# Embedding in blocks of 512 rows, late items and adjacency, and a fifth direct group

## What was changed

The embedding is loaded in 25 blocks of 512 rows (the last of 256) into eight slots, each for two tiles; a partition holds four rows in a block, and tile and table rows are laid out accordingly. Before, there were 49 loads of 256 rows into eight slots of one tile. A fifth direct group takes a row slot, so the staging slots fall from eight to seven; the direct entries are now 13, 20, 27, 34 and 41. Of the items only the 72 columns of the first round are loaded and turned into indices at the start; the other 792 columns are loaded by GpSimd's queue at group 14 and turned into indices by VectorE in steps 18, 20 and 22 of the main loop. Of the adjacency, sets 0 and 1 are loaded among the tiles (with blocks 9 to 14), and the third only when the last tile's store has landed.

```diff
--- before.py
+++ after.py
@@ -28,20 +28,25 @@
 LINEAR = 640
 PART = LINEAR // 2
 TABLE_TILE = 256
-TABLE_SLOTS = 8
+EMB_SLOTS = 8
+EMB_BLOCKS = 25
+STAGE_SLOTS = 7
 TABLE_TILES = -(-VOCAB // TABLE_TILE)
 TABLE_ROWS = TABLE_TILES * TABLE_TILE
 COPIES = TABLE_ROWS - VOCAB
 SPLIT_AT = 20
-ADJ_FROM = 10
+ADJ_FROM = 9
 BANK = 512
-DIRECT, DIRECT_AT, DIRECT_STEP = 4, 13, 7
+DIRECT, DIRECT_AT, DIRECT_STEP = 5, 13, 7
 ENTRIES = TABLE_TILES + DIRECT
 WARM = 8
 COLUMNS = 2 * (FULL_ROUNDS + 1) * BODY
+EARLY = 2 * BODY
+REST_AT = 14
+REST_STEPS = (18, 20, 22)
 
 assert BODY % ROW_SLOTS == 0 and BODY % (X_SLOTS * AGG_BANKS) == 0 and BODY % (TRIO * ADJ_SLOTS) == 0
-assert DIRECT + TABLE_SLOTS <= ROW_SLOTS
+assert DIRECT + STAGE_SLOTS <= ROW_SLOTS
 assert BODY % TAIL_SLOTS == 0 and GROUPS % 2 == 0 and LAST % 2 == 0 and ROW_SLOTS % 2 == 0
 
 
@@ -128,7 +133,7 @@
         ones = sbuf("ones", [128, 128])
         spread = sbuf("spread", [128, 2, 128])
         ident = sbuf("ident", [128, 128])
-        emb_rows = sbuf("emb_rows", [128, TABLE_SLOTS, 2, HIDDEN])
+        emb_rows = sbuf("emb_rows", [128, EMB_SLOTS, 4, HIDDEN])
         rows = sbuf("rows", [128, ROW_SLOTS, 2, ROW])
         rz = sbuf("rz", [128, TAIL_SLOTS, 2, 2 * HIDDEN])
         new = sbuf("new", [128, TAIL_SLOTS, 2, HIDDEN])
@@ -158,7 +163,7 @@
         w_low_ready = sem("w_low_ready")
         banks_marked = sem("banks_marked")
         zeroed = sem("zeroed")
-        emb_loaded = [sem(f"emb_loaded{s}") for s in range(TABLE_SLOTS)]
+        emb_loaded = [sem(f"emb_loaded{s}") for s in range(EMB_SLOTS)]
         ident_loaded = sem("ident_loaded")
         emb_transposed = sem("emb_transposed")
         w_tab_high_ready = sem("w_tab_high_ready")
@@ -168,7 +173,7 @@
         state_copied = sem("state_copied")
         linear_done = sem("linear_done")
         row_ready = sem("row_ready")
-        row_stored = [sem(f"row_stored{s}") for s in range(TABLE_SLOTS)]
+        row_stored = [sem(f"row_stored{s}") for s in range(STAGE_SLOTS)]
         lane_ready = sem("lane_ready")
         limit_ready = sem("limit_ready")
         wrap_ready = sem("wrap_ready")
@@ -192,8 +197,16 @@
         result_ready = sem("result_ready")
         result_stored = [sem(f"result_stored{s}") for s in range(2)]
 
-        emb_v = emb.rearrange("(t p r) h -> t p r h", p=128, r=2)
-        table_v = table.rearrange("(t p r) h -> t p r h", p=128, r=2)
+        def block_rows(source, d):
+            low, high = 2 * d * TABLE_TILE, min(2 * (d + 1) * TABLE_TILE, TABLE_ROWS)
+            return source[low:high, :].rearrange("(p r) h -> p r h", p=128)
+
+        def emb_of(t):
+            return emb_rows[:, t // 2 % EMB_SLOTS, 2 * (t % 2):2 * (t % 2) + 2, :]
+
+        def table_of(t):
+            return block_rows(table, t // 2)[:, 2 * (t % 2):2 * (t % 2) + 2, :]
+
 
         def halves(pair, low, high):
             return pair[0:HALF, :].rearrange("p (q c) -> p q c", q=2)[:, :, low:high]
@@ -206,12 +219,14 @@
 
         @block.sync
         def _(sp):
-            def load_emb(t):
-                s, r = t % TABLE_SLOTS, t // TABLE_SLOTS
+            def load_emb(d):
+                s, r = d % EMB_SLOTS, d // EMB_SLOTS
                 if r > 0:
-                    sp.wait_ge(state_copied, t - TABLE_SLOTS + 1)
-                    sp.wait_ge(emb_transposed, entry_of(t - TABLE_SLOTS) + 1)
-                sp.dma_start(emb_rows[:, s, :, :], emb_v[t]).then_inc(emb_loaded[s], 16)
+                    free = 2 * (d - EMB_SLOTS) + 1
+                    sp.wait_ge(state_copied, free + 1)
+                    sp.wait_ge(emb_transposed, entry_of(free) + 1)
+                n = min(2, TABLE_TILES - 2 * d) * 2
+                sp.dma_start(emb_rows[:, s, 0:n, :], block_rows(emb, d)).then_inc(emb_loaded[s], 16)
 
             def load_block(r, s, half, b):
                 slot = (s // TRIO) % ADJ_SLOTS
@@ -229,14 +244,17 @@
             load_emb(0)
             sp.dma_start(ident[:, :], identity).then_inc(ident_loaded, 16)
             sp.dma_start(spread[:, :, :], b_agg).then_inc(spread_loaded, 16)
-            for t in range(1, TABLE_TILES):
-                load_emb(t)
-                if t == ADJ_FROM:
+            for d in range(1, EMB_BLOCKS):
+                load_emb(d)
+                if d == ADJ_FROM:
                     sp.wait_ge(zeroed, 2)
-                k = t - ADJ_FROM
-                if 0 <= k < 6 * ADJ_SLOTS:
-                    load_block(0, k // 6 * TRIO, k % 6 // 3, k % 3)
-
+                k = d - ADJ_FROM
+                if 0 <= k < 6:
+                    load_block(0, 0, k // 3, k % 3)
+                    load_block(0, TRIO, k // 3, k % 3)
+            sp.wait_ge(row_stored[(TABLE_TILES - 1) % STAGE_SLOTS],
+                       16 * len(range((TABLE_TILES - 1) % STAGE_SLOTS, TABLE_TILES, STAGE_SLOTS)))
+            load_adj(0, 2 * TRIO)
 
             def step(r, s):
                 if s % TRIO == 0:
@@ -260,7 +278,7 @@
             pool.iota(lane[:, :], [[0, 1]], base=0, channel_multiplier=1).then_inc(lane_ready, 1)
             pool.memset(adj[:, :, :, :, :], 0.0).then_inc(zeroed, 1)
             pool.memset(result[:, :, :, :], 0.0).then_inc(zeroed, 1)
-            pool.dma_start(item[:, :], items).then_inc(items_loaded, 16)
+            pool.dma_start(item[:, 0:EARLY], items[:, 0:EARLY]).then_inc(items_loaded, 16)
 
             def load_index(r, s):
                 pool.tensor_copy(near_index[:, s // ROW_SLOTS, :],
@@ -277,8 +295,8 @@
                         out=rows[:, g, q, H_AT:ROW], out_offset=None, in_=emb,
                         in_offset=bass.IndirectOffsetOnAxis(ap=near_index[:, 0, 2 * g + q:2 * g + q + 1], axis=0),
                     ).then_inc(rows_loaded[g], 16)
-            for s in range(TABLE_SLOTS):
-                pool.wait_ge(row_stored[s], 16 * len(range(s, TABLE_TILES, TABLE_SLOTS)))
+            for s in range(STAGE_SLOTS):
+                pool.wait_ge(row_stored[s], 16 * len(range(s, TABLE_TILES, STAGE_SLOTS)))
 
 
             def step(r, s):
@@ -288,6 +306,7 @@
                     pool.wait_ge(diff_ready, r * (BODY // 2) + (s - ROW_SLOTS) // 2 + 1)
                 part = s // ROW_SLOTS
                 if s % ROW_SLOTS == 0:
+                    pool.wait_ge(index_ready, 1 if is_first(r) else 2)
                     load_index(r, s)
                     pool.wait_ge(near_index_ready, r * (BODY // ROW_SLOTS) + part + 1)
                 pool.sem_inc(gathers_begun, 1)
@@ -298,6 +317,8 @@
                         out=rows[:, slot, q, :], out_offset=None, in_=table,
                         in_offset=bass.IndirectOffsetOnAxis(ap=near_index[:, part, at:at + 1], axis=0),
                     ).then_inc(rows_loaded[slot], 16)
+                if is_first(r) and s == REST_AT:
+                    pool.dma_start(item[:, EARLY:COLUMNS], items[:, EARLY:COLUMNS]).then_inc(items_loaded, 16)
 
             over_groups(pool, step)
 
@@ -315,14 +336,14 @@
             def transpose_emb(i):
                 g, t = direct_at(i), tile_at(i)
                 if g is None:
-                    pe.wait_ge(emb_loaded[t % TABLE_SLOTS], 16 * (t // TABLE_SLOTS + 1))
+                    pe.wait_ge(emb_loaded[t // 2 % EMB_SLOTS], 16 * (t // 2 // EMB_SLOTS + 1))
                 else:
                     pe.wait_ge(rows_loaded[g], 32)
                 if i >= 2:
                     pe.wait_ge(emb_split, i - 1)
                 at = (i % 2) * BANK
                 for n in range(2):
-                    source = emb_rows[:, t % TABLE_SLOTS, n, :] if g is None else rows[:, g, n, H_AT:ROW]
+                    source = emb_of(t)[:, n, :] if g is None else rows[:, g, n, H_AT:ROW]
                     last = nc.tensor.transpose(agg_ps[:, at + n * 128:at + (n + 1) * 128], source, ident[:, :])
                 last.then_inc(emb_transposed, 1)
 
@@ -438,10 +459,10 @@
             nc.scalar.activation(w_tab_high[:, :], w_tab_sb[:, :], ACT.Copy).then_inc(w_tab_high_ready, 1)
 
             def store_rows(t):
-                s = t % TABLE_SLOTS
+                s = t % STAGE_SLOTS
                 act.wait_ge(row_ready, 2 * (entry_of(t) + 1))
                 act.wait_ge(state_copied, t + 1)
-                act.dma_start(table_v[t], rows[:, DIRECT + s, :, :]).then_inc(row_stored[s], 16)
+                act.dma_start(table_of(t), rows[:, DIRECT + s, :, :]).then_inc(row_stored[s], 16)
 
             for i in range(ENTRIES):
                 at = (i % 2) * BANK
@@ -452,10 +473,10 @@
                     .then_inc(emb_high_ready, 1)
                 if direct_at(i) is None:
                     t = tile_at(i)
-                    s = t % TABLE_SLOTS
-                    if t >= TABLE_SLOTS:
-                        act.wait_ge(row_stored[s], 16 * (t // TABLE_SLOTS))
-                    nc.scalar.activation(rows[:, DIRECT + s, :, H_AT:ROW], emb_rows[:, s, :, :], ACT.Copy)\
+                    s = t % STAGE_SLOTS
+                    if t >= STAGE_SLOTS:
```

(37 more changed lines are left out.)

## What the kernel has to compute

```python
hidden = emb[items]                                  # 2048 x 50 x 128
input_in  = A[:, :, :50] @ (hidden @ w_in.T + b_in) + b_iah
input_out = A[:, :, 50:] @ (hidden @ w_out.T + b_out) + b_oah
gi = concatenate([input_in, input_out], axis=2) @ w_ih.T + b_ih
gh = hidden @ w_hh.T + b_hh
resetgate = sigmoid(i_r + h_r)                       # i_*, h_*: thirds of gi, gh
inputgate = sigmoid(i_i + h_i)
newgate = tanh(i_n + resetgate * h_n)
out = newgate + inputgate * (hidden - newgate)
```

## The kernel as it stood

| | before |
|---|---|
| time, median of 3 (lowest to highest) | 1417.91 us (1417.68 to 1418.42) |
| profiled execution, its own time | 1418.83 us |
| its span in the trace | 1417.0 us |
| TensorE busy | 1397.9 us (99%) |
| VectorE busy | 1121.2 us (79%) |
| ScalarE busy | 1008.3 us (71%) |
| GpSimd busy | 845.7 us (60%) |
| mean DMA rate over the span | 334 GB/s |

### One profiled run, no edit

The page is one execution under the profiler, slowest core; times in us unless marked ns, Lnnn a source line. Parts: engine busy times, 40 slices in busy tenths (PEclk is TensorE's granted clock), DMA queues, the critical chain, the costliest instruction groups (busy, mean ns, idle before and its releaser), DMA issues.

```text
span 1417.0 us, 29688 instructions
## 1 busy us (share of the span) xinstructions
PE 1397.9 (99%) x8968; PEld 1394.2 (98%) x8968; DVE 1121.2 (79%) x2014; ACT 1008.3 (71%) x2157; POOL 845.7 (60%) x863
## 2 busy tenths in 40 slices
PE   8998999999999999999999999999999999999998
PEld 8998999999999999999999999999999999999998
DVE  7995778777777777877877877877877877877877
ACT  3333777777777777777777777777777777777776
POOL 4002766666666666666666666666666666666660
PEclk9999999999999999999999999999999999999999
DMA  9998999999999999999999999999999999999993
GB/s 327 412 413 323 350 371 331 345 336 334 338 337 332 340 329 326 347 330 332 340 339 336 333 335 335 334 340 331 332 338 335 336 333 328 336 340 334 335 341 111
DMA packets 166951, 473.62 MB, mean 334 GB/s; under 512 B 31232, under 2 KB 81984, under 8 KB 166912
## 3 DMA queue, kind: packets, MB, share of 16 engines
q0 software_dynamic: 65296, 320.31, 65.8%
q1 hardware_dynamic: 93856, 113.04, 24.7%
q10 hardware_dynamic: 7760, 39.78, 6.9%
HBM read 380.73 MB, written 92.27 MB: 334 GB/s over the span
## 4 chain that ended last, share of the span: by engine, by line
PE 96%; DMA 2%; DVE 1%; issue 0%; ACT 0%; SPq 0%; POOL 0%; DVEq 0%; POOLq 0%
PE gate_ps L405 60%; PE agg_ps L388 29%; PE gate_ps L339 6%; DMA emb_rows<-emb 1%; PE agg_ps L326 1%; DMA table<-rows 1%; DMA spread<-b_agg 0%; DVE rows L549 0%; DMA rows<-table,near_index 0%; PE gate_ps L311 0%; DVE diff L616 0%; DVE result L622 0%; DVE clamped L581 0%; DVE new L597 0%; DVE diff L609 0%
## 5 line engine op out<-in xcount | busy, mean ns | idle before, releaser
L297 POOL DMA_INDIRECT rows<-table,near_index x812 | 824.4, 1015 | 501.4 <-issue 217.0
L405 PE MATMUL gate_ps<-w_high,x_high 128*125 128x384 f32 x1640 | 595.5, 363 | 1.1 <-ACT gate_ps L480 1.1
L405 PE MATMUL gate_ps<-w_high,x_low 128*125 128x384 f32 x1640 | 555.0, 338 | 0.0
L405 PE MATMUL gate_ps<-w_low,x_high 128*125 128x384 f32 x1640 | 552.9, 337 | 0.0
L388 PE MATMUL agg_ps<-adj,rows 125*128 125x150 f32 x3280 | 486.7, 291 | 5.3 <-DMA rows<-table,near_index 5.3
L388 PEld LDWEIGHTS agg_ps<-adj,rows 125*128 125x128 f32 x3280 | 464.8, 190 | 5.7 <-DMA rows<-table,near_index 5.7
L472 ACT ACTIVATE x_high<-agg_ps 128x500 fp32r<-128x500 f32 x410 | 243.6, 594 | 172.2 <-PE agg_ps L388 169.7
L490 ACT ACTIVATE rz<-gate_ps 125x512 f32<-125x512 f32 x410 | 244.8, 597 | 148.1 <-PE gate_ps L405 146.9
L597 DVE TENSOR_TENSOR new<-rz,rows 125x256 f32<-125x256 f32 x410 | 174.6, 426 | 194.6 <-ACT rz L490 184.3
L589 DVE TENSOR_TENSOR x_low<-agg_ps,x_high 128x500 fp32r<-128x500 f32 x410 | 279.0, 680 | 52.9 <-ACT x_high L472 12.1
L405 PEld LDWEIGHTS gate_ps<-w_high,x_high 128*125 128x125 f32 x1640 | 305.6, 186 | 1.4 <-DVE x_low L589 1.4
(11 more groups left out here) (41 smaller groups left out, 444.8 us busy)
## 6 DMA issues: line engine op xcount, KB each, us to landing
out<-result SPq DMA_DIRECT2D x205, 256.0 KB
adj<-adjacency SPq DMA_DIRECT2D x548, 75.0 KB
table<-rows ACTq DMA_DIRECT2D x49, 768.0 KB, 7.8
rows<-table,near_index POOLq DMA_INDIRECT x812, 6.3
adj<-adjacency SPq DMA_DIRECT2D x274, 37.5 KB
emb_rows<-emb SPq DMA_DIRECT2D x49, 128.0 KB, 8.7
item<-items POOLq DMA_DIRECT2D x1, 432.0 KB, 6.2
w_all<-w_ih ACTq DMA_DIRECT2D x1, 384.0 KB, 4.3
```

The costliest lines, as they stand in the source:

```text
L297: pool.indirect_dma_start(out=rows[:, slot, q, :], out_offset=None, in_=table, in_offset=bass.IndirectOffsetOnAxis(ap=near_index[:, part, ...
L405: last = nc.tensor.matmul(pair[0:HALF, q * BANK:q * BANK + GATES * HIDDEN], x[:, x_slot, 2 * n + q, 0:HALF], w[:, n, :], start=False, stop ...
```

## Timing with the edit

New time over old: 0.9945, so faster.

The changed kernel took 1410.36 us (median of six runs, 1409.66 to 1412.33) against 1418.16 us (1417.42 to 1418.93) for the kernel before, run beside it: a ratio of 0.9945, 95% interval 0.9935 to 0.9956, or 7.8 us less. The profiled execution took 1410.37 us, with a span of 1408.2 us.

A forecast was written before the change was run, and what follows sets the result against it. TensorE and the DMA engines were both taken as full in the table stage, later work as TensorE's own. Terms -2.5 + 1.95 - 3.1 - 1.5 + 1 gave -4.2 us, leaned to -6: 1412.0 us, range 1406.5 to 1416.0.

The forecast's parts named there:

- a lean beyond the sum: Whole kernel: from the summed -4.2 us to -6, for later embedding-load savings and a gather wait that may close wholly.
- all the rest: Table stage and first gathers: 2.5 us saved by index work, embedding loads and bytes together, 1 us given back.
- The extra entry: Table stage: the fifth direct group costs TensorE one more entry, 1.95 us.
- The moved group: Main loop: one group's aggregation and gates, 1.02 + 2.11 = 3.1 us, move into the wait for the gathers.
- The slow clock: Behind the gather wait: wait shrinks to some 2.5 us, slow clock costing about 3 us appears half the time, minus 1.5.
- The index arithmetic: Chain from 19.41 to about 21.80 us: on 72 of 864 columns it almost vanishes, giving TensorE about 2.2 us.
- The waits for the embedding between 67 and 78 us: Table stage: loads sixteen tiles ahead remove most of the 1.6 us TensorE loses between 70 and 80 us.
- loads of 512 rows start more bytes in the idle opening: Opening of the kernel: larger loads move more bytes while DMA is idle; no size of its own, within the shared 2.5 us.
- the bytes: Table stage: third adjacency set and items, 0.78 MB, leave the full DMA engines, 1.9 us at 422 GB/s.
- Larger first loads and adjacency beside the first gathers: Opening and first gathers: larger loads beside the weights and adjacency beside the gathers cost together 1 us.
- The rival, staging slots and adjacency that hold the gathers back by 5.7 us: Stores and first gathers: held back as much as the old wait, 1422 us; slower overall had chance 0.05.

## Review

### Why the prediction was right, and which of its terms were not

The time, 1410.36 us, lies in the range of 1406.5 to 1416.0 us around the predicted 1412.0, and the direction was the likeliest one. The mechanism of the fifth direct group was right, work moved into the wait for the gathers and with it the end of the slow clock behind the wait. The sum of the terms was not: it came to -4.2 us, against -7.8 us measured, and only a lean beyond the sum, to -6 us, brought the forecast near. The terms that were wrong erred to one side. The prediction counted -2.65 us for the fifth group (1.95 - 3.1 - 1.5), and it gave 3.5 us alone and 4.3 us in the change. It counted -1.5 us for all the rest (-2.5 + 1), and that gave 3.2 us without the fifth group, mostly by another way than the one that was priced.

**The main cause.** Two parts of the change give about half of the gain each. One is the fifth direct group. It moves one group's aggregation and gates (3.1 us) into the time in which TensorE waits for the first rows gathered from the finished table, and shortens that wait from 5.3 to 1.3 us, so that the granted clock stays at 1.00. Added alone to the kernel before, it gave 3.5 us (1414.33 against 1417.85 us); taken out of the changed kernel, it cost 4.3 us (1414.67 us). The other is the way the embedding, the adjacency and the items are loaded: without the fifth group the changed kernel is still 3.2 us faster than the kernel before (1414.67 against 1417.85 us), and its last table store lands at 123.54 instead of 128.69 us. Together the two halves make 6.7 us by themselves and 7.8 us in the change.

**The extra entry was predicted to cost 1.95 us; it cost nothing.** TensorE does end the table stage 1.85 us (in the changed kernel) or 2.4 us (in the kernel before) later with it. But nothing waits for TensorE there. The gathers wait for the stores, and the last store lands at 123.51 with five direct groups and 123.54 with four, and in the kernel before at 128.54 with five and 128.69 with four. The prediction said that the DMA engines were as full as TensorE, applied this to the savings, and did not apply it to the cost: a direct entry stores no table rows, and so it is free where the stores set the end.

**The moved group was right,** 3.1 us.

**The slow clock was priced at half of 3 us; it went wholly.** The prediction expected a wait of some 2.5 us and gave the slow clock an even chance. Before, the aggregation and the gates behind the wait took 2.37 + 3.84 us against 1.02 + 2.11 us later in the loop, 3.1 us more, at a granted clock of 0.50, the lower of the two levels (1.2 instead of 2.4 GHz). After, they take 1.29 + 2.10 us. The runs with other waits show both sides: TensorE resumed at the low clock after 5.3, 6.2 and 3.6 us without work, and at full clock after the waits of 2.9 us and less. The Trainium skill, "TensorE: Matmul & The Clock Gate", section "HAM oscillation — how this bites in real kernels", describes this, matmuls that find the clock throttled after a wait for DMA; the traces agree, with 0.50 behind the long waits and 1.00 behind the short ones.

**The two gains of the fifth group do not simply add.** The moved group and the clock make 5.9 us (3.1 + 2.8), but the trace of the kernel before with the fifth group alone is only 4.5 us ahead behind the wait, and the medians differ by 3.5 us. The rest is the gather: the first rows from the table landed 8.4 us behind the last store, where they took 6.7 us before.

**The index arithmetic was priced at 2.2 us; it is worth nothing that can be measured.** With all 864 columns turned into indices at the start the kernel took 1410.26 us. The arithmetic is on the chain that the profile draws through TensorE and VectorE at 20 us, and together with the load of all items it moves the end of the table matmuls by 1.8 us, but the last store by only 1.1 us. Of that 1.0 us is left behind the first gathers, and the trace gets half of it back in the main loop.

**The waits for the embedding between 67 and 78 us went, as predicted, but they were not what counts.** A late issue is one part of them. In the kernel before, with one load and one adjacency block per tile, each issue took 1.0 to 1.8 us against a full DMA system, while TensorE needed a tile every 1.98 us:

```profile
47.03 1.30 SPq L214 DMA_DIRECT2D emb_rows<-emb  x1
48.38 1.28 SPq L220 DMA_DIRECT2D adj<-adjacency  x1
49.75 1.35 SPq L214 DMA_DIRECT2D emb_rows<-emb  x1
51.14 1.22 SPq L220 DMA_DIRECT2D adj<-adjacency  x1
```

The queue fell behind by about 0.7 us a tile. The load of tile 28, for which TensorE waited longest, was issued at 59.8 us, 6.4 us after TensorE had taken up the tile whose slot it fills. The other part is the landing, 13 us later. The changed kernel has half as many loads, and its adjacency is issued by 40 us:

```profile
36.49 0.35 SPq L229 DMA_DIRECT2D emb_rows<-emb  x1
36.89 2.86 SPq L235 DMA_DIRECT2D adj<-adjacency  x2
40.46 32.20 SPq L229 DMA_DIRECT2D emb_rows<-emb  x8
```

Halving the loads' lead, halving their size or loading the third adjacency set early again each left TensorE without these waits, so none of the three is needed by itself to remove them; which is enough in the kernel before was not tried, and that SyncE's queue is their origin is argued from the traces, not shown.

**What the loads give is the drain at the end of the stage.** With a lead of sixteen tiles the last embedding load is issued by 83 us, with eight tiles in blocks of the same size by 100 us, and before by 101 us. The deeper lead moves 6.35 instead of 5.52 MB in the first 20 us, in which the DMA engines are not full; the 0.83 MB are worth 2.0 us at the 420 GB/s of the full stage. With the lead cut to eight tiles (and SyncE's loop kept in place) the last store took 8.39 us to land instead of 5.92 us, much as before (8.36 us), and landed 1.95 us later. The kernel lost 3.9 us (1414.26 us): 3.1 us of it up to the gates behind the aggregation of group 6, of which 1.6 us are the low clock behind a wait of 3.6 us. How much is lost hangs on the length of that one wait: in another kernel with the same lead the store landed equally late, the wait came out at 2.9 us, the clock stayed up, and only 1.1 us were lost up to there.

The items early moved the last store by 1.1 us and the third adjacency set early by 1.4 us, so these two and the lead account for 4.5 of the 5.2 us by which it lands sooner. In the time only the lead is clear of the intervals: the items early made no difference, and the 1.3 us of the third set are not resolved. The size of the loads was not tried without other effects. The prediction had the lead's part only as a clause ("loads of 512 rows start more bytes in the idle opening"), which was right, and counted 2.5 us for it, the index work, the waits and the bytes together.

**Larger first loads and adjacency beside the first gathers were priced at 1 us.** The first is not seen: the bias sum at the start ends at 10.0 us after and 10.1 us before. The second is about right. The first gathered rows landed 7.7 us behind the last store instead of 6.7 us, and 8.2 us in the changed kernel without the fifth group, where it is the same group's gather as before. With the third set loaded early again the way from the last store to the gates behind the aggregation of group 6 was 1.2 us shorter, which the later store took back (1411.64 us); two traces whose code is the same up to there differ by 0.6 us in this, so it is no exact figure.

**The rival, staging slots and adjacency that hold the gathers back by 5.7 us, did not come about.** With seven slots no engine waited for a store in the middle of the stage, but for 1.4 us of ScalarE with the third set loaded early again, and TensorE had no wait from that.

### What to carry to other kernels

Where a stage ends with a store that others wait for, ask what sets the landing of the last store before pricing work on the compute engines: compute that stores nothing was free here (1.95 us predicted, 0 measured), while loads moved early out of the drain brought the last store 2 us forward and the time 3.9 us down. How much more such work would be free was not tried; the shortest landing of a last store in any of the traces is 5.2 us. Independent work that fills a wait is worth its own time plus the slow clock behind the wait, less what the awaited data comes later: here 3.1 + 2.8 us on paper, and 3.5 to 4.3 us measured. And when an edit moves time in a part of the kernel that it does not touch, count the instructions ahead of the loop on each queue before believing a story about the edit.

### What the runs showed of the hardware that was not expected

SyncE's program is sensitive to where its loop lies. With 154 or 202 instructions ahead of a loop of 212 (as built) its queue made 18 instruction transfers in the whole run, and with 158 or 194 it made 63, which is five more for each of the nine times that the loop goes back to its start; the kernels with 63 lost 7 to 10 us in the main loop. Four instructions that waited for nothing cost 7.3 us (1417.68 against 1410.36 us). The transfers are small, 0.52 MB of 473 MB; what costs is the time that SyncE stands still for them. SyncE issued nothing for 5.6 us at the turn of the loop (0.8 us without them), the adjacency came late, and TensorE waited for it 5.9 us in total, in six places. The Trainium skill, "Runtime: NRT & Kernel Launch", section "Instruction fetch mechanics", says that a taken branch to a target outside the part of the program that is held must first fetch it by DMA; the transfers and the gap agree. It gives 16 KiB for a refill, and SyncE's transfers here are 0.15 MB / 18, about 8 KB each, so here the measurement decides. What decides where the loop may begin is not shown: four starts were tried, and two of them were bad. The changed kernel is at most four instructions from this loss, and the measured 7.8 us hold only for its program as it stands.
